# The gates of all sequences from one product, each sequence's row spread by a transfer, in a four-layer transformer kernel

### What does this kernel compute?

```python
def _L3_xcond_ref(x, c, brain_tokens, adaln_w, adaln_b, ...):
    mod = jax.nn.silu(c) @ adaln_w.T + adaln_b      # (16, 9 * 128)
    shift_sa, scale_sa, gate_sa, shift_ca, scale_ca, gate_ca, shift_ff, scale_ff, gate_ff = jnp.split(mod, 9, axis=-1)
    h = modulate(ln(x), shift_sa, scale_sa)
    ...                                             # self attention, 16 heads of 8
    x = x + gate_sa[:, None, :] * h
    h = modulate(ln(x), shift_ca, scale_ca)
    ...                                             # cross attention
    x = x + gate_ca[:, None, :] * h
    h = modulate(ln(x), shift_ff, scale_ff)
    h = jax.nn.silu(h @ w1.T) * (h @ w3.T) @ w2.T
    x = x + gate_ff[:, None, :] * h
    return x
```

### What was edited?

The 16 gate products become one, whose output has one row for each sequence on 16 partitions; VectorE adds the bias there once and writes `gate_rows`. One transfer stores it to DRAM; after the sum that ends block 7 of a sequence, a transfer reads that sequence's row and writes it to all 128 partitions of the same place in `VV` where the gates stood before. The steps "gb" and the sums of blocks 9 to 11 wait for this transfer. The scheduler's tables `TURN`, `AHEAD`, `LEAN`, `FAVOUR` and `KEEP` have other values (two lines of `FAVOUR` are shown), and the order of all engines is made anew from them.

```diff
-TURN = [0, 0, 0, -4, -4, 2, 5, -3, 7, 1, 0, -3, 0, -8, 13, 24]
-AHEAD = {"small": 9.3, "flat": 4.8}
+TURN = [0, 0, 0, -9, -4, 2, 5, -3, 7, 1, -13, -3, 0, -8, 13, 24]
+AHEAD = {"flat": 2.4, "rope": 4.0}
...
-LEAN = {PE: 0.00172, DVE: 0.0, ACTE: 0.0, POOL: 0.0}
+LEAN = {PE: 0.00173, DVE: 0.0, ACTE: 0.0, POOL: 0.0}
...
-    (PE, "MX", "small"): -12, (PE, "O", "flat"): -2, (PE, "O", "rope"): -20, (PE, "PJ", "rope"): -6,
+    (PE, "MX", "small"): -16, (PE, "O", "flat"): -2, (PE, "O", "rope"): -24, (PE, "PJ", "rope"): -6,
...
@@ steps_of
-        add(POOL, "gb", 0.41, (DVE, "G", L3_SELF, s))
+        add(POOL, "gb", 0.41, (DVE, "sum", L3_SELF - 1, s), (DVE, "G", L3_SELF, 0))
...
-            add(PE, "G", 0.65, (PE, "T"), fills=("G",))
-            add(DVE, "G", 0.46, (PE, "G"), empties="G")
+            if s == 0:
+                add(PE, "G", 0.65, fills=("G",))
+                add(DVE, "G", 0.46, (PE, "G"), empties="G")
@@ arrival
-    if step == "FOLD":
+    if step in ("FOLD", "G"):
         return 45.0
@@ build
+        gate_rows = sb("gate_rows", S, 3 * D)
+        all_gates = nc.dram_tensor("all_gates", (S, 3 * D), fp32, kind="Internal").ap()
...
+        gates_loaded = [sem(f"gates_loaded{p}") for p in range(STREAMS)]
+        gates_out = sem("gates_out")
@@ sync: the queue that follows VectorE's order
+            all_out = []
             for _, step, b, s in ORDER[DVE]:
...
+                elif step == "sum" and b == L3_SELF - 2:
+                    p = s % STREAMS
+                    if not all_out:
+                        all_out.append(s)
+                        sp.wait_ge(done[DVE], DONE[DVE, "G", L3_SELF, 0])
+                        sp.dma_start(all_gates, gate_rows[:, :]).then_inc(gates_out, 16)
+                        sp.wait_ge(gates_out, 16)
+                    count = DONE[DVE, "sum", b, s]
+                    if fresh(sp, done[DVE], count):
+                        sp.wait_ge(done[DVE], count)
+                    sp.dma_start(gates[p], all_gates[s].partition_broadcast(128)).then_inc(gates_loaded[p], 16)
@@ tensor
                 elif step == "G":
                     wt = weights("gate3")
                     vacated()
-                    mm(bank(u, 0, 3 * D), siluT[:, s:s + 1].broadcast_to([128, N]), wt[:, :],
-                       start=True, stop=True).then_inc(done[PE], 1)
+                    mm(ps[0:S, u[0], 0:3 * D], siluT[:, :], wt[:, :], start=True, stop=True).then_inc(done[PE], 1)
@@ gpsimd, step gb
-                    unit = UNIT[L3_SELF, s, "G"]
-                    by, count = EMPTY[unit]
-                    if fresh(pool, done[by], count):
-                        pool.wait_ge(done[by], count)
+                    if fresh(pool, gates_loaded[p], 16 * (s // STREAMS + 1)):
+                        pool.wait_ge(gates_loaded[p], 16 * (s // STREAMS + 1))
+                    if fresh(pool, rows_loaded, 16):
+                        pool.wait_ge(rows_loaded, 16)
                     tt(gb[p], gates[p][:, D:2 * D], row("o10"), ALU.mult).then_inc(done[POOL], 1)
@@ vector, residual_sum of blocks 9 to 11
+                if fresh(dve, gates_loaded[p], 16 * (s // STREAMS + 1)):
+                    dve.wait_ge(gates_loaded[p], 16 * (s // STREAMS + 1))
@@ vector, step G
-                    tt(gates[p], bank(u, 0, 3 * D), row("g0", 3), ALU.add).then_inc(done[DVE], 1)
+                    if fresh(dve, rows_loaded, 16):
+                        dve.wait_ge(rows_loaded, 16)
+                    tt(gate_rows[:, :], ps[0:S, u[0], 0:3 * D], row("g0", 3)[0:S, :], ALU.add).then_inc(done[DVE], 1)
```

More of the change, by code:

```diff
@@ L58 @@
 AGE = 14.8
-TURN = [0, 0, 0, -4, -4, 2, 5, -3, 7, 1, 0, -3, 0, -8, 13, 24]
-AHEAD = {"small": 9.3, "flat": 4.8}
-LEAN = {PE: 0.00172, DVE: 0.0, ACTE: 0.0, POOL: 0.0}
+TURN = [0, 0, 0, -9, -4, 2, 5, -3, 7, 1, -13, -3, 0, -8, 13, 24]
+AHEAD = {"flat": 2.4, "rope": 4.0}
+LEAN = {PE: 0.00173, DVE: 0.0, ACTE: 0.0, POOL: 0.0}
 FAVOUR = {
[L67 to L71, removed]
-    (PE, "MX", "small"): -12, (PE, "O", "flat"): -2, (PE, "O", "rope"): -20, (PE, "PJ", "rope"): -6,
-    (PE, "PT", "flat"): -2, (PE, "PT", "rope"): 10, (PE, "Q", "small"): 2, (PE, "S", "flat"): -4,
[L74 to L84, removed]
@@ L87 @@
-KEEP = {
[L88 to L93, removed]
+    (POOL, "RK", "rope"): -14, (POOL, "inverse", "small"): 44, (POOL, "power", "ff"): 26,
@@ new lines @@
+    (POOL, "prob", "rope"): -46, (POOL, "xb", "ff"): -96, (POOL, "xb", "small"): 8, (ACTE, "O", "flat"): 62,
+    (ACTE, "O", "rope"): -2, (ACTE, "U0", "ff"): -28, (ACTE, "V", "rope"): 2, (ACTE, "exp", "flat"): -28,
+    (ACTE, "exp", "rope"): -176, (ACTE, "exp", "small"): -28, (PE, "G", "small"): 48, (PE, "K", "rope"): -18,
+    (PE, "MX", "small"): -16, (PE, "O", "flat"): -2, (PE, "O", "rope"): -24, (PE, "PJ", "rope"): -6,
+    (PE, "PT", "flat"): -2, (PE, "PT", "rope"): 10, (PE, "Q", "small"): 2, (PE, "S", "flat"): -4,
@@ new lines @@
+    (PE, "S", "rope"): 12, (PE, "S", "small"): 90, (PE, "T", "flat"): -66, (PE, "T", "rope"): -4,
+    (PE, "T", "small"): 2, (PE, "V", "flat"): 2, (PE, "V", "rope"): -40, (PE, "V", "small"): -30,
+    (PE, "VAR", "small"): 46, (DVE, "CT", "rope"): 174, (DVE, "FOLD", "small"): 78, (DVE, "HC", "small"): 166,
+    (DVE, "K", "flat"): -68, (DVE, "K", "rope"): -22, (DVE, "K", "small"): -124, (DVE, "PT", "flat"): 10,
+    (DVE, "PT", "rope"): 52, (DVE, "Q", "flat"): 200, (DVE, "T", "ff"): 98, (DVE, "T", "flat"): -4,
@@ new lines @@
+    (DVE, "T", "small"): 42, (DVE, "U1", "ff"): 68, (DVE, "V", "small"): 4, (DVE, "VAR", "small"): 22,
+    (DVE, "aggr", "flat"): 32, (DVE, "aggr", "rope"): -154, (DVE, "factors", "small"): -32,
+    (DVE, "heads", "small"): -26, (DVE, "max", "small"): -34, (DVE, "norm", "ff"): 6, (DVE, "norm", "rope"): -12,
+    (DVE, "rcp", "rope"): -14, (DVE, "rcp", "small"): 100, (DVE, "squares", "small"): 114,
+    (DVE, "stats", "rope"): -200, (DVE, "sum", "ff"): -28, (DVE, "sum", "flat"): 96, (DVE, "sum", "small"): 8}
@@ new lines @@
+KEEP = {
+    (PE, "D", "ff"): 1, (PE, "FOLD", "small"): 3, (PE, "G", "small"): 4, (PE, "HC", "small"): 1,
+    (PE, "K", "flat"): 2, (PE, "K", "rope"): 2, (PE, "KV", "small"): 1, (PE, "MODA", "rope"): 3,
+    (PE, "MODB", "rope"): 1, (PE, "MX", "small"): 1, (PE, "O", "flat"): 2, (PE, "O", "rope"): 1,
+    (PE, "PJ", "flat"): 2, (PE, "PJ", "rope"): 1, (PE, "PT", "flat"): 3, (PE, "PT", "rope"): 2,
+    (PE, "PT", "small"): 2, (PE, "Q", "flat"): 1, (PE, "Q", "rope"): 1, (PE, "Q", "small"): 2,
+    (PE, "S", "flat"): 2, (PE, "S", "small"): 2, (PE, "T", "flat"): 1, (PE, "T", "small"): 2, (PE, "U1", "ff"): 2,
+    (PE, "V", "rope"): 3, (PE, "V", "small"): 1, (PE, "VAR", "small"): 3}
```

### What does the profiler show before the change?

How to read it: one execution, slowest core, us unless ns; L and a number is a source line. 1 busy time by engine, 2 the same in 40 slices (tenths; PEclk the granted TensorE clock), 3 DMA queues, 4 the chain that set the end, 5 groups by cost and what they waited for, 6 DMA issues and landing times.

```text
span 1466.0 us, 40764 instructions
## 1 busy us (share of the span) xinstructions
PE 1394.7 (95%) x15176; PEld 1165.7 (80%) x15176; DVE 1306.7 (89%) x3601; ACT 1153.1 (79%) x4946; POOL 860.3 (59%) x981
## 2 busy tenths in 40 slices
PE   6999999999989999999999999999999999999887
PEld 6788778888767878888888878788878888888755
DVE  7998889899999898987898999999998888989797
ACT  2567899698676788888899857777889879878585
POOL 5556675346576775455556475866685545445553
PEclk9999999999999999999999999999999999999988
DMA  9300000000000000000000000000000000000000
GB/s 291 132 2 2 2 2 2 2 2 4 10 8 4 8 2 2 2 2 2 2 2 6 10 8 2 7 9 8 2 2 2 2 2 2 2 2 4 2 5 7
DMA packets 15222, 20.66 MB, mean 14 GB/s; under 512 B 4400, under 2 KB 11568, under 8 KB 15024
## 3 DMA queue, kind: packets, MB, share of 16 engines
q1 hardware_dynamic: 13328, 14.32, 3.2%
q10 hardware_dynamic: 1696, 3.72, 0.7%
HBM read 16.99 MB, written 1.05 MB: 12 GB/s over the span
## 4 chain that ended last, share of the span: by engine, by line
PE 66%; DVE 20%; ACT 10%; issue 1%; POOL 1%; ACTq 0%; DMA 0%; SPq 0%; POOLq 0%; DVEq 0%
PE ps L784 13%; PE ps L908 11%; ACT E L998 8%; PE ps L949 6%; PE ps L935 6%; PE ps L800 6%; DVE negmax L1303 5%; PE ps L810 4%; PE ps L871 4%; PE ps L960 3%; PE ps L885 3%; PE ps L922 3%; PE ps L898 3%; DVE E L1466 2%; DVE E L1369 1%
## 5 line engine op out<-in xcount | busy, mean ns | idle before, releaser
L998 ACT ACTIVATE E<-ps,negmax 128x128 f32<-128x128 f32 x2048 | 727.1, 425 | 62.6 <-DVE negmax L1303 62.1
L1146 POOL TENSOR_TENSOR E<-E,rinv 128x512 f32<-128x512 f32 x450 | 470.6, 1055 | 219.9 <-DVE rinv L1312 217.7
L998 ACT ACTIVATION_READ_ACCUMULATOR E<-ps,negmax 128x1 f32 x2048 | 536.0, 265 | 0.0
L1303 DVE TENSOR_REDUCE negmax<-ps 128x4 f32<-128x512 f32 x512 | 331.2, 679 | 35.3 <-PE ps L871 15.0
L908 PE MATMUL ps<-consts,E 128*128 128x128 f32 x2048 | 295.4, 279 | 15.1 <-POOL E L1146 6.2
L908 PEld LDWEIGHTS ps<-consts,E 128*128 128x128 f32 x2048 | 232.8, 143 | 72.9 <-POOL E L1146 30.8
L1036 ACT ACTIVATE E<-ps 128x512 f32<-128x512 f32 x251 | 152.1, 632 | 93.9 <-PE ps L908 93.4
L1466 DVE COPY E<-ps 128x512 f32<-128x512 f32 x261 | 175.2, 680 | 14.7 <-PE ps L908 13.4
L1139 POOL TENSOR_TENSOR E<-E,prod 128x512 f32<-128x512 f32 x122 | 156.0, 1286 | 52.3 <-DVE prod L1372 45.4
L1085 POOL TENSOR_TENSOR rstd<-ve,consts 128x1 f32<-128x1 f32 (+1 forms) x192 | 109.3, 574 | 115.6 <-DVE ve L1256 105.6
L1117 POOL TENSOR_TENSOR xb<-X,rows 128x128 f32<-128x128 f32 x120 | 54.9, 459 | 140.9 <-DVE X L1214 112.5
(11 more groups left out here) (155 smaller groups left out, 2765.8 us busy)
## 6 DMA issues: line engine op xcount, KB each, us to landing
w_f<-res_f SPq DMA_DIRECT2D x6, 256.0 KB, 9.8
w_cq<-res_cq SPq DMA_DIRECT2D x2, 512.0 KB, 9.8
w_co<-res_co SPq DMA_DIRECT2D x2, 512.0 KB, 13.3
w_f<-res_f SPq DMA_DIRECT2D x2, 512.0 KB, 7.4
out_x<-X SPq DMA_DIRECT2D x16, 64.0 KB, 1.5
E<-in_x SPq DMA_DIRECT2D x15, 64.0 KB, 1.8
w_ck<-res_ck SPq DMA_DIRECT2D x2, 384.0 KB, 10.7
w_cv<-res_cv SPq DMA_DIRECT2D x2, 384.0 KB, 11.9
```

What stands on the lines that cost most here:

```text
L998: last = nc.scalar.activation(E[p][:, h, :], bank(u, j * N, (j + 1) * N), ACT.Exp, bias=negmax[p][:, h:h + 1], accum_out=sums[p][:, h:h + 1])
L1146: tt(e, e, rinv[p][:, T4 * g:T4 * g + T4].unsqueeze(2).broadcast_to([N, T4, N]), ALU.mult).then_inc(done[POOL], 1)
L1303: nc.vector.tensor_reduce(negmax[p][:, T4 * g:T4 * g + T4], bank(u).rearrange("p (h m) -> p h m", h=T4), AX, ALU.max, negate=True).then_in ...
```

### How long did it take before?

| | |
|---|---|
| median of 3 runs | 1469.57 us (1467.28 to 1472.38) |
| the profiled execution | 1467.77 us, span 1466.0 us |
| mean granted TensorE clock | 0.991 of full |
| TensorE (PE) busy | 1394.7 us, 95% |
| VectorE (DVE) busy | 1306.7 us, 89% |
| ScalarE (ACT) busy | 1153.1 us, 79% |
| GpSimd (POOL) busy | 860.3 us, 59% |
| chain that ended last | PE 66%, DVE 20%, ACT 10%, issue 1%, POOL 1% |

### What did the forecast say?

The prediction took TensorE to bound the kernel: 1469.6 - 9.9 us for 15 products = 1459.7 us, with nothing for sums or transfers. Taking 1 us more off for the new order, it gave 1458.5 us, range 1449 to 1467.

### Faster or slower?

About level: a run takes 0.38% less time than it did.

The changed kernel takes 1464.72 us (median of 6 runs, 1463.94 to 1465.65) against 1469.53 us before (6 runs, 1467.28 to 1472.38). The ratio is 0.9962, with a 95% interval of 0.9952 to 0.9971. By the ratio that is 5.6 us less, about half of what was forecast.

What follows compares the result with a forecast made beforehand.

Steps and rivals of the forecast that it cites:

- TensorE bounds the kernel: From 600 to 900 us TensorE is busy 98% at full clock, so what leaves it shortens the kernel nearly one for one.
- 15 x 0.66 = 9.9 us for the products: On TensorE, each gate product costs 0.66 us from its start to the next product's; removing 15 saves 9.9 us.
- The sums are off the bounding engine: VectorE loses 15 sums of 0.44 us, 6.6 us in all, only easing its 20% of the final chain.
- The order made anew: New weights, ahead limits and turns can move several microseconds either way; 1 us more was taken off.
- No wait comes of the transfers: One small store and 16 row transfers, queued a block ahead on DMA engines 2% busy, should cause no wait.
- 12 us more idle time: Strongest contrary case: worse fill or drain idles TensorE 12 us more, or transfers hold up a sequence; about 1473 us.
- faster was the right side: For the whole kernel, chances were 0.80 faster, 0.13 within 0.3% and 0.07 slower.

### Why the direction was right and the gain was half

**Outright:** in the old order the 15 gate products and 15 sums stood in waits that were there anyway. Taking them out of that order, with the one product and the transfers put in, gained nothing: 1469.46 against 1468.86 us, ratio 1.0006 (0.9997 to 1.0015). On the smaller set of steps the new order of all engines is then worth 0.44% (6.5 us), which is the whole gain and a little more. In that order there is no free place for the old work: put back, the products add 0.36% (5.3 us) and the sums another 0.25% (3.7 us). With all the old work in it, the new order is 0.23% (3.4 us) slower than the old one. So the change can be read as 0.9 - 6.5 or as 3.4 - 5.3 - 3.7, both -5.6 us, the measured ratio of 0.9962. These sums close because their terms come from the same ratios, and each term is known to about 2 us.

- *TensorE bounds the kernel, 98% busy in the middle, so what leaves it shortens the kernel nearly one for one.* This step failed. 98% busy says that nearly every wait has something put into it, not that each product lies on the path. Behind a transpose TensorE had to wait for VectorE to write `hT`, the transposed input of the next product; at 272 us the gate product filled just that wait. Without it the next product started 0.77 us after the one ahead, as before, with 0.49 us of idle time shown in its place. With the old order kept and the gate steps taken out, the trace moved only 0.4 us ahead from 120 to 1240 us, where ten products of 0.66 us had stood. From 100 to 1370 us, at the full clock, TensorE was busy 5.6 us less and idle 5.6 us more.
- *15 x 0.66 = 9.9 us for the products.* The size of one was read rightly: in the new order, where it was put back between two ready products, taking it out shortened the span from 0.76 to 0.11 us. But of 10.2 us taken out in this way, 7.2 us were left 60 records later and 5.3 us by the timed runs at the end. In the old order the 15 were worth 1.7 us by the medians, 1471.93 us without and 1473.58 us with them, which is within the noise.
- *The sums are off the bounding engine and only ease VectorE.* Wrong by size in the new order: about 3.7 us for 15 sums of 0.44 us. VectorE is 90% busy there and holds 24% of the chain that ended last.
- *The order made anew gives about 1 us more.* It gave 6.5 us on the smaller set of steps and took 3.4 us on the full one, so its worth is not one number that can be added behind the products. The tables were taken for a small tuning on top of the gain. They were what turned a removed step into time at all: with the changed steps and the old tables the kernel took 1503.35 us, 2.15% slower than before.
- *No wait comes of the transfers.* Right. They land in 3.0 us, no wait is put down to them, and with the old order kept the run went from level with the kernel before to 0.4 us ahead of it between 120 and 1240 us, with twelve transfers in that stretch. The 0.85 us that it fell back at 1249 us came with a slow copy on VectorE, not with a wait for a transfer.
- Two figures of the forecast do not follow from its own terms: 1459.7 less 1 us is 1458.7, not 1458.5, and 12 us more idle time on top of 1459.7 would be 1471.7, not 1473 us. Neither touches the range.
- The range held the result and faster was the right side, but partly by luck. The products were worth 5.3 us and not 9.9, and the two terms put at 0 and at -1 us, the sums and the order, were -3.7 and +3.4 us and nearly cancelled.

The Trainium skill, on the page "Perfetto Trace Analysis", in the section "Identifying the Most-Contended Engine", says that the matmul busy share is not a good measure of how close a kernel is to roofline, that is, to the chip's peak. No run here compares the share with that peak. What the trace shows is that it does not price a step either: TensorE was busy 95% of the span, and its 16 gate products had records of 13.4 us together (16 x 0.66 = 10.6 us by their starts); 15 of them could be struck out of the old order without any change in time.

What stays open. First, how 7.2 us became 5.3 at the end. In the profiled pair the changed kernel starts the first 100 us 1.1 us behind the run with the products, before any of them. It is 5.6 us ahead at 1404 us, so it has gained 6.7 us, and 4.1 us ahead at the end. So about 1.5 us go in the drain, where TensorE's granted clock is lower than in the run with the products (see below). No run held the clock fixed, so this share is only argued. Second, the products and sums were put back just beside another product of their sequence, not where a scheduler would have put them; how little they could cost in the new order is not known. Third, it was not tried whether the old set of steps could be ordered better with tables of its own. That the change of steps was needed to reach 1464.72 us is therefore not shown, only that this new order needs it.

### What carries over to other kernels?

In a kernel whose order is packed by a scheduler, the busy share of the bounding engine does not price a step. Look at what stands behind it: if the next instruction, or one of the next few, waits for another engine anyway, the step is filler and its removal is worth little until the order is made anew. And judge a change of steps and a change of order apart, by a run with the old order and the steps struck out, and by a run with the new order and the old work put back; here neither gained anything alone.

### What did the runs show of the hardware?

**The time of one and the same kernel goes with its mean granted clock, over several microseconds.** The old order without the gate steps took 1467.18 us with a mean granted clock of 0.996 and 1474.22 us with 0.989, in ten runs of one program. In the profiled runs of the old and the new order the clock is below full in the first 100 us and in the drain. The changed kernel (first fence) and the new order with the products (second) in the drain, by windows:

```profile
1370.00:1390.00 20.00, 17.96 (x153) 16.03 (x149) 16.35 (x58) 9.89 (x24) 10.73 (x12) 1.00 0.05 11
1390.00:1410.00 20.00, 16.01 (x139) 10.59 (x140) 18.45 (x53) 17.68 (x94) 13.84 (x13) 0.83 0.03 9
1410.00:1430.00 20.00, 16.96 (x154) 11.83 (x152) 18.19 (x47) 14.79 (x76) 11.55 (x13) 0.85 0.02 5
```

```profile
1370.00:1390.00 20.00, 19.23 (x176) 18.10 (x175) 15.57 (x60) 10.83 (x26) 10.40 (x15) 1.00 0.06 21
1390.00:1410.00 20.00, 14.47 (x119) 9.02 (x117) 19.18 (x55) 15.00 (x74) 14.62 (x12) 1.00 0.03 7
1410.00:1430.00 20.00, 16.21 (x190) 11.54 (x189) 19.74 (x53) 16.13 (x83) 11.77 (x14) 1.00 0.02 6
```

With TensorE busy 17.96 of 20 us ahead of it, the mean granted clock was 0.83 and 0.85 in the next two windows, so part of each ran at 1.2 instead of 2.4 GHz. With the products in it TensorE was busy 19.23 us, and the clock stayed at 1.00. Over all runs the kernel with the products was granted 0.994 to 0.998 and the changed one 0.992 to 0.996. In the old order it was not so: with the products and without the sums 0.988 to 0.993, without both 0.988 to 0.996. So that more work on TensorE keeps the clock up is not shown.

**A copy on VectorE took 0.22 or 1.08 us by which engine began first.** At 1249 us in the old order, a 128 x 128 copy that began 0.10 us ahead of a GpSimd product took 0.22 us. When it began 0.04 us behind it, it took 1.08 us, and 1.09 us in the two other runs of that order. The step of VectorE that runs beside the GpSimd product takes 1.05 to 1.08 us either way, so moving by 0.14 us against GpSimd cost the kernel 0.85 us. What the copy waited for is not shown.

**A row of 1.5 KB read 128 times from DRAM.** Sixteen of these transfers, 192 KB each, landed in 2.9 to 3.8 us in the changed kernel, 3.0 us at the median.
